# Attention of a sandwich layer on 32x32 strips: scores of 32 queries by 48 keys in TensorE column groups, VectorE turns, GpSimd subtraction

## The chip, the cores and the metric

One Trainium2 chip; the program runs on all 8 of its cores, each on its own 1024 of the 8192 tokens (with 8 more on either side). The metric is the device time in microseconds of the slowest core. The kernel before takes 664.39 us, the median of 3 runs (663.62 to 664.91). Engines: PE is TensorE, DVE VectorE, ACT ScalarE, POOL GpSimd, SP SyncE.

## What is computed

```python
x = x + layernorm(attn(layernorm(x)))       # x: 8192 x 2048, 32 heads of 64
x = x + layernorm(ffn(layernorm(x)))
# attn: q, k, v = x @ qkv_w.T ; s = (q @ k.T) * 64**-0.5
#       m[i, j] = (8 - |i-j|/2) / 8  for i-8 <= j < i+8, else 0
#       p = softmax(where(m != 0, s * m, -inf)) ; out = (p @ v) @ proj_w.T + proj_b
# ffn:  out = (layernorm(x) @ sign(weight).T) * max|weight| * gamma + beta
```

A query sees 16 keys, its own neighbourhood. So the scores are a narrow band, and each core needs only its own tokens and 8 on either side.

## The kernel before

A core first normalizes its tokens and turns them (lnT, features on partitions), then multiplies by the weights of the values (L592, the V stage; the 16 halo tokens in column groups, L608), then runs the attention stage, then the tail: output projection and feed-forward layer (L700), with the second layer norm and the residuals on the other engines.

The attention stage is a software pipeline over 64 steps, four to a phase. A phase is one pair of heads (16 phases). In each step TensorE's queue holds 20 of the phase's 80 projection matmuls (`qk`, L614: five groups of 16, two of 512 query columns and three of 347 or 346 key columns, into three banks in turn) and between them one step of attention: two `scores` matmuls of 128 queries by 2 x 144 keys (L647; the keys lie in KTz, padded with zeros so that both heads share a matmul), five turns of the normalized weights into a PSUM bank (`transposes`, L655 and L656; the fifth takes the 16 end keys of four strips), and the `values` matmuls (L668, and L670 for the end keys with Vt).

The other engines, per step: VectorE multiplies scores by the mask (`mask`, L1006), takes the maximum (L1083) and the reciprocal of the sum (L1072), copies queries, half of the keys and half of the outputs out of PSUM, and takes the largest weight of one strip of the next layer in every other step (`amax`, L1022). GpSimd adds the mask's bias (`bias`, L478), multiplies by the reciprocal (L532, L534) and issues the loads: `load_strip` (L470) brings one of the two weight strips of a later phase, in steps 1 and 2 of four, at the head of the step. ScalarE takes the exponent of each of four strips with the maximum as its bias and the sum as its second output (L893), copies the turned weights out of PSUM (L880, L882), the other half of keys and outputs, and takes signs of the next layer's weights (`sign`, L822).

Strips of Q and K weights have four slots, two phases' worth: `load_strip(n)` waits until the phase two before its own has been projected. SyncE loads the next layer's weights in 32 strips (fwstage, L417), each as soon as `sign` and `amax` have used the one two before it. At step 64 GpSimd waits for the last projection group and issues the last two blocks of the output projection's weights (Wp, L474) and three smaller loads. TensorE, meanwhile, has 112 matmuls of the first seven tail groups (`early` and `lead`) that need only the first two blocks or the third; the eighth group needs the fourth.

```python
    order = lead + rest + ffn                     # lead: 8 groups, the last two need Wp blocks 2 and 3
    if G == STEPS:                                # GpSimd, behind the stage
        g_.wait_ge(group_mm, 5 * STEPS // 4)
        load_proj(2)
        load_proj(3)
```

Of the kernel before, what the change touches and what calls it, by code (L numbers as in the profile page):

```python
# [20 lines left out]
NT = 8  # L21
TOK = OWN + 2 * HALO
KWIN = 144
KG = 347
SW = NT * KWIN
PSTEP = 5 * 128
# [9 lines left out]
STEPS = 64  # L36
LAG_S = 3
LAG_T = LAG_S + 3
QUERIES = 2 * KWIN
# [22 lines left out]
def build_program():  # L62
# [34 lines left out]
    rolled = place("rolledb", 128, BF16, at_small + 256)  # L97
# [26 lines left out]
    Vt = place("Vt", 16 * 4 * 128, BF16, at_f + 24576)  # L124
    KTz = place("KTz", 4 * TOK, BF16, at_f + 40960)
    pstrip = place("pstrip", 2 * PSTEP, BF16, at_f + 49280)
    vhal = place("vhal", NB, F32, at_f + 60032, rows=64)
    QT = place("QT", 2 * OWN, BF16, at_f + 51840)
    tstrip = place("tstrip", 12 * KWIN, F32, at_f + 55936)
    ptbuf = place("ptbuf", 8 * 128, BF16, at_f + 62848)  # L130
    ptail = place("ptail", 2 * 64, BF16, at_f + 64896)
# [16 lines left out]
    Vt4 = Vt[:].rearrange("p (h s c) -> p h s c", s=4, c=128)  # L148
# [7 lines left out]
    tbank = banks[5][:].bitcast(BF16)  # L156
    obank = banks[6]
# [53 lines left out]
    def v_end(ng, b, h2):  # L211

        p0 = 32 * (2 * (b % 2) + h2)
        return Vt4[p0:p0 + 16, 4 * ng:4 * ng + 4, b // 2, 64 * h2:64 * h2 + 64]
# [18 lines left out]
    k_evv = sem("k_evacuated_v")  # L233
    k_evs = sem("k_evacuated_s")
# [4 lines left out]
    maxed = sem("maxed")  # L239
    exped = sem("exped")  # L240
    recip = sem("recip")
    normed = sem("normed")
    p_tr = sem("p_transposed")
    p_ev = sem("p_evacuated")
    o_mm = sem("o_mm")
    o_evv = sem("o_evacuated_v")
    o_evs = sem("o_evacuated_s")
# [16 lines left out]
    def ts(g):  # L264
        return tstrip[:, (g % 3) * 4 * KWIN:(g % 3 + 1) * 4 * KWIN]

    def ts3(g):
        return ts(g).rearrange("p (u c) -> p u c", c=KWIN)

    def pu(g):  # L270
        return pstrip[:, (g % 2) * PSTEP:(g % 2) * PSTEP + 512].rearrange("p (u c) -> p u c", c=128)

    def p_ends(g):

        return pstrip[:, (g % 2) * PSTEP + 512:(g % 2 + 1) * PSTEP]

    def pt(g):
        return ptbuf[:, (g % 2) * 512:(g % 2 + 1) * 512]

    def pt_end(g, i):  # L280

        return ptail[64 * i:64 * i + 64, (g % 2) * 64 + 32 * i:(g % 2) * 64 + 32 * i + 32].rearrange(
            "p (h c) -> p h c", c=16)

    def window(mask_, g, i):
        b = 2 * (g % 4) + i
        return mask_[:, b * KWIN:(b + 1) * KWIN][:, None, :].broadcast_to([128, 2, KWIN])

    def neg_max(g):
        return soft[:, (g % 4) * 12:(g % 4) * 12 + 4]  # L290

    def total(g):
        return soft[:, (g % 4) * 12 + 4:(g % 4) * 12 + 8]

    def rtotal(g):
        return soft[:, (g % 4) * 12 + 8:(g % 4) * 12 + 12]

    def done_groups(G, half):

        return [n for n in range(5 * STEPS // 4) if step(G) and (16 * n + 15) // 10 == 2 * G + half]  # L300

    def o_out(g, h2):
        ph, i = divmod(g, 4)
        return (attnT[h2 * 64:h2 * 64 + 64, ph * OWN + 256 * i:ph * OWN + 256 * i + 256]
                .rearrange("p (b c) -> p b c", c=128),
                obank[h2 * 64:h2 * 64 + 64, :].rearrange("p (b h c) -> p b h c", h=2, c=128)[:, :, h2, :])
# [10 lines left out]
    def att_strip(G):  # L317

        kc, odd = divmod(G - 11, 4)
        i = 2 * kc + odd // 2  # L320
        return i if kc >= 0 and odd % 2 == 0 and i < ATT_STRIPS else None
# [9 lines left out]
    early = [(i, kc) for i in range(4) for kc in range(14)]  # L331

# [68 lines left out]
    with nc.Block() as blk:  # L401
# [51 lines left out]
        def _(g_):  # L453
# [22 lines left out]
            def bias(g, i):  # L476
                g_.wait_ge(masked, 2 * g + i + 1)
                g_.tensor_add(ts3(g)[:, 2 * i:2 * i + 2, :], ts3(g)[:, 2 * i:2 * i + 2, :],  # L478
                              window(maskb, g, i)).then_inc(biased, 1)
# [16 lines left out]
            for n in range(len(V_ITEMS)):  # L496
# [13 lines left out]
                if 1 <= vt < 8:  # L510
                    g_.wait_ge(*v_evacuated(n))
                    for h2 in range(2):
                        g_.tensor_copy(v_end(ng, vt - 1, h2), VTOK4[0:16, 4 * ng:4 * ng + 4, vt, 64 * h2:64 * h2 + 64]  # L513
                                       ).then_inc(vt_made, 1)
            g_.wait_ge(mask_in[1], 16)
            g_.wait_ge(vt_made, 56)
            for G in range(STEPS + LAG_T):
                g, r_ = G - LAG_S, G - LAG_S - 2
                if step(G) and G % 4 in (1, 2) and 1 <= G // 4 < 15:
                    load_strip(2 * (G // 4 + 1) + G % 4 - 1)  # L520
# [7 lines left out]
                if step(r_):  # L528
                    g_.wait_ge(recip, r_ + 1)
                    if r_ >= 2:  # L530
                        g_.wait_ge(p_tr, r_ - 1)
                    g_.tensor_mul(p_ends(r_).rearrange("p (u c) -> p u c", c=32)[:, :, 0:16], ts3(r_)[:, :, 128:KWIN],  # L532
                                  rtotal(r_)[:, :, None].broadcast_to([128, 4, 16]))
                    g_.tensor_mul(pu(r_), ts3(r_)[:, :, 0:128],  # L534
                                  rtotal(r_)[:, :, None].broadcast_to([128, 4, 128])).then_inc(normed, 1)
                if step(g):
                    bias(g, 0)
                    bias(g, 1)
# [21 lines left out]
        def _(t):  # L560
# [53 lines left out]
            def qk(n0, n1):  # L614
                for n in range(n0, n1):
# [3 lines left out]
                    if kc == 0:  # L619
# [4 lines left out]
                        else:  # L624
                            p0, g0 = divmod(gg - 3, 5)
                            if groups[g0][0]:
                                t.wait_ge(k_evv, 3 * p0 + k_through[g0])
                                t.wait_ge(k_evs, 3 * p0 + k_through[g0])
# [9 lines left out]
            def scores(g, i):  # L638
                ph, b = g // 4, 2 * (g % 4) + i
                t.wait_ge(q_ev, 2 * ph + b // 4 + 1)  # L640
                t.wait_ge(k_evv, 3 * ph + (128 * b + KWIN - 1) // KG + 1)
                t.wait_ge(k_evs, 3 * ph + (128 * b + KWIN - 1) // KG + 1)
                if 2 * g + i >= 2:
                    t.wait_ge(masked, 2 * g + i - 1)
                elif i == 0:
                    t.wait_ge(*v_evacuated(31))
                t.matmul(sbanks[i][:, 0:QUERIES], qt(ph)[:, 128 * b:128 * b + 128],  # L647
                         ktz(ph)[:, :, 128 * b:128 * b + KWIN], start=True, stop=True).then_inc(score_mm, 1)

            def transposes(g):  # L650
                t.wait_ge(normed, g + 1)
                if g:
                    t.wait_ge(p_ev, g)
                for u in range(4):
                    t.transpose(tbank[:, u * 128:u * 128 + 128], pu(g)[:, u, :], ident[:])  # L655
                last = t.transpose(tbank[:, 512:640], p_ends(g), rolled[:])  # L656
# [632 lines left out]
```

## Time and profile before

| | |
|---|---|
| median of 3 runs | 664.39 us (663.62 to 664.91) |
| span of the profiled execution, slowest core (1) | 661.5 us |
| spans of all cores | 658.1 to 661.5 us |
| TensorE busy | 621.4 us (94%) |
| VectorE busy | 412.8 us (62%) |
| ScalarE busy | 340.2 us (51%) |
| GpSimd busy | 244.2 us (37%) |

A span runs from a core's first to its last instruction; the time of a run has the launch and the end around it. Busy is the time in which an engine has some instruction at work; matmuls overlap, so a row of TensorE has the start of a group of matmuls and a length that ends with the last one's result, some 0.17 us after its last column has gone in. How far two groups' starts lie apart is therefore a better measure than their lengths.

### The profile page before, as it was taken

How to read it: one execution, taken by the hardware profiler on the slowest of the kernel's cores; microseconds unless marked ns; L12 is line 12 of the kernel's file. 1: busy time of each engine (PE TensorE's matmuls, PEld its weight loads, DVE VectorE, ACT ScalarE, POOL GpSimd, SP SyncE). 2: the span in 40 equal slices, each digit the busy share in tenths (PEclk: the TensorE clock that was granted, in tenths of full speed). 3: DMA queues.
4: the chain of work that ended last, by engine and by line, in shares of the span. 5: the costliest groups of instructions: out<-in, count | busy, mean ns of one | idle time of the engine just before them, and what ended most of it. 6: DMA issues, size and time to landing. Idle time of an engine off the chain costs nothing.

```text
span 661.5 us, 12799 instructions; the slowest of 8 cores (658.1 to 661.5 us)
## 1 busy us (share of the span) xinstructions
PE 621.4 (94%) x3664; PEld 330.6 (50%) x3664; DVE 412.8 (62%) x798; ACT 340.2 (51%) x1016; POOL 244.2 (37%) x394
## 2 busy tenths in 40 slices
PE   0799999999999999999999999899999999999990
PEld 0544444445666666666666666444444444444440
DVE  5975100203667777777777777532888884776766
ACT  3352000101778888888888888812544341424344
POOL 6112132122766777766676776700010010000000
PEclk9999999999999999999999999999999999999996
DMA  7999959920346666565566663795768869547465
GB/s 218 266 242 228 159 90 154 169 49 1 65 96 122 118 121 125 127 128 129 128 128 123 123 125 82 128 162 167 212 191 240 202 191 355 126 127 221 161 174 207
DMA packets 35028, 102.24 MB, mean 155 GB/s; under 512 B 18946, under 2 KB 18946, under 8 KB 28674
## 3 DMA queue, kind: packets, MB, share of 16 engines
q0 software_dynamic: 10944, 67.11, 45.2%
q1 hardware_dynamic: 24018, 34.31, 20.8%
q8 instruction: 33, 0.54, 0.3%
q14 instruction: 33, 0.27, 0.2%
HBM read 114.00 MB, written 16.78 MB: 198 GB/s over the span
## 4 chain that ended last, share of the span: by engine, by line
PE 81%; DMA 10%; DVE 3%; issue 2%; ACT 2%; POOL 0%; DVEq 0%; ACTq 0%; POOLq 0%
PE bank L631 33%; PE bank L700 26%; PE bank L592 14%; DMA xbuf<-x_shard 5%; DMA Wp<-proj_wt 5%; PE bank L647 2%; PE bank L655 2%; PE bank L668 2%; ACT junk L919 1%; DVE bnst L963 1%; ACT fbuf L925 1%; PE bank L608 1%; DVE fbuf L1103 1%; PE bank L656 0%; DVE fbuf L1204 0%
## 5 line engine op out<-in xcount | busy, mean ns | idle before, releaser
L631 PE MATMUL bank<-lnT,wbf 128*128 128x512 bf16 (+2 forms) x1280 | 248.4, 338 | 0.0
L631 PEld LDWEIGHTS bank<-lnT,wbf 128*128 128x128 bf16 x1280 | 122.8, 98 | 83.6
L893 ACT ACTIVATE tstrip<-tstrip,soft 128x144 f32<-128x144 f32 x256 | 103.0, 403 | 37.4 <-DVE soft L1083 36.5
L478 POOL TENSOR_TENSOR tstrip<-tstrip,maskb 128x288 f32<-128x288 f32 x128 | 93.3, 730 | 75.0 <-DVE tstrip L1006 74.8
L700 PE MATMUL bank<-Wp,attnT 128*128 128x512 bf16 x512 | 112.9, 379 | 1.5 <-DMA Wp<-proj_wt 1.0
L592 PE MATMUL bank<-vwbf,lnT 128*128 128x512 bf16 x512 | 112.9, 381 | 0.0
L700 PE MATMUL bank<-Wf,attnT 128*128 128x512 fp8e4 x512 | 110.7, 379 | 0.0
L1006 DVE TENSOR_TENSOR tstrip<-bank,maskm 128x288 f32<-128x288 f32 x128 | 58.1, 454 | 49.5 <-PE bank L647 48.0
L700 PEld LDWEIGHTS bank<-Wf,attnT 128*128 128x128 bf16 x512 | 50.1, 98 | 60.4
L700 PEld LDWEIGHTS bank<-Wp,attnT 128*128 128x128 bf16 x512 | 49.6, 98 | 60.5 <-issue 2.4
L592 PEld LDWEIGHTS bank<-vwbf,lnT 128*128 128x128 bf16 x512 | 49.9, 98 | 59.4 <-issue 1.4
L534 POOL TENSOR_TENSOR pstrip<-tstrip,soft 128x512 bf16<-128x512 f32 x64 | 66.6, 1041 | 0.0
L513 POOL COPY Vt<-VTOK 16x256 bf16<-16x256 bf16 x56 | 22.0, 392 | 95.4 <-ACT VTOK L807 50.7
L1000 DVE CAST VTOK<-bank 128x512 bf16<-128x512 f32 x16 | 10.9, 686 | 69.5 <-PE bank L592 69.5
L548 POOL DMA_DIRECT2D y_scratch<-abuf x8 | 4.4, 548 | 124.3 <-DVE abuf L1190 124.3
L807 ACT CAST VTOK<-bank 128x512 bf16<-128x512 f32 x16 | 9.4, 587 | 77.9 <-PE bank L592 77.9
L893 ACT ACTIVATION_READ_ACCUMULATOR tstrip<-tstrip,soft 128x1 f32 x256 | 47.8, 187 | 0.0
L1083 DVE TENSOR_REDUCE soft<-tstrip 128x4 f32<-128x576 f32 x64 | 47.4, 740 | 0.0
L880 ACT COPY ptbuf<-bank 128x512 bf16<-128x512 bf16 x64 | 37.5, 586 | 12.4 <-PE bank L656 11.2
L1022 DVE TENSOR_REDUCE amaxc<-fwstage 128x1 f32<-128x1024 f32 x32 | 38.5, 1209 | 5.2 <-DMA fwstage<-ffn_wt 5.2
L647 PE MATMUL bank<-KTz,QT 128*128 128x288 bf16 x128 | 36.6, 286 | 0.0
L822 ACT ACTIVATE Wf<-fwstage 128x1024 fp8e4<-128x1024 f32 x32 | 33.1, 1041 | 5.9 <-DMA fwstage<-ffn_wt 5.9
(109 smaller groups left out, 683.8 us busy)
## 6 DMA issues: line engine op xcount, KB each, us to landing
fwstage<-ffn_wt SPq DMA_DIRECT2D x32, 512.0 KB, 6.5
wbf<-qk_strips POOLq DMA_DIRECT2D x32, 512.0 KB, 6.7
xbuf<-x_shard POOLq DMA_DIRECT2D x8, 1024.0 KB, 17.6
Wp<-proj_wt POOLq DMA_DIRECT2D x4, 2048.0 KB, 33.7
xre<-x_shard POOLq DMA_DIRECT2D x8, 1024.0 KB, 8.1
y_scratch<-abuf POOLq DMA_DIRECT2D x8, 1024.0 KB, 5.0
ybuf<-y_scratch SPq DMA_DIRECT2D x8, 1024.0 KB, 8.3
out<-fbuf POOLq DMA_DIRECT2D x7, 1024.0 KB, 10.1
```

The lines of the kernel that those rows point to most:

```text
L478: g_.tensor_add(ts3(g)[:, 2 * i:2 * i + 2, :], ts3(g)[:, 2 * i:2 * i + 2, :], window(maskb, g, i)).then_inc(biased, 1)
L534: g_.tensor_mul(pu(r_), ts3(r_)[:, :, 0:128], rtotal(r_)[:, :, None].broadcast_to([128, 4, 128])).then_inc(normed, 1)
L592: last = t.matmul(vbanks[n % 4][:], lnT[:, kc * TOK + 128 * vt:kc * TOK + 128 * vt + 128], vwbf[:, (ng % 2) * FULLW + kc * NB:(ng % 2) * F ...
L631: last = t.matmul(qkbanks[gg % 3][:, 0:wd], wslot(2 * ph + is_k)[:, kc * 128:(kc + 1) * 128], lnT[:, kc * TOK + c0:kc * TOK + c0 + wd], st ...
L647: t.matmul(sbanks[i][:, 0:QUERIES], qt(ph)[:, 128 * b:128 * b + 128], ktz(ph)[:, :, 128 * b:128 * b + KWIN], start=True, stop=True).then_i ...
L700: last = t.matmul(bank(i), attnT[:, kc * OWN + 128 * t_:kc * OWN + 128 * t_ + 128], rhs, start=(kc == 0), stop=(kc == 15))
L822: s.activation(fw_sign(i), fw_slot(i), AF.Sign, saturate=False).then_inc(signed, 1)
L880: s.copy(pt(h), tbank[:, 0:512])
L893: last = s.activation(ts3(m)[:, u, :], ts3(m)[:, u, :], AF.Exp, bias=neg_max(m)[:, u:u + 1], accum_out=total(m)[:, u:u + 1])
L1006: v.tensor_mul(ts3(g)[:, 2 * i:2 * i + 2, :], sbanks[i][:, 0:QUERIES].rearrange("p (h c) -> p h c", c=KWIN), window(maskm, g, i)).then_inc ...
L1022: v.reduce_max(amaxc[:, i:i + 1], fw_slot(i), axis=AX.X, apply_absolute_value=True).then_inc(amaxed, 1)
L1083: v.reduce_max(neg_max(m), ts3(m), axis=AX.X, negate=True).then_inc(maxed, 1)
```

## The change

The attention stage runs in 32 steps, two to a phase, each of 40 projection matmuls and 8 units (4 blocks of 128 queries, 2 heads). A block is cut into four strips of 32 queries, which lie on four quarters of the partitions; a strip is scored against its own 48 keys.

- TensorE: 16 `scores` matmuls a step (32 queries by 2 x 48 keys), each on 32 columns of the array; no turns; `values` in 16 matmuls of 128 columns and 4 of 64, also on 32 columns each, directly behind the scores. Outputs go to two banks in turn.
- VectorE: `mask`, maximum, sum and reciprocal once a step for 8 units of 48; the turns by 11 instructions on 32x32 blocks (`turn_main`, `turn_rest`); no copies of queries, keys or outputs.
- GpSimd: `bias`, then `lower` (subtracts the maximum) and, a step later, `normalize`. Of the two strips' loads one comes in even steps behind `lower`, one in odd steps behind `normalize`. `normalize` of step 30 stands ahead of the Wp loads.
- ScalarE: one exponent a step, without bias and sum; all copies of queries, keys and outputs.
- SyncE: unchanged. One strip of the next layer is taken in each of 27 steps.

```diff
-STEPS = 64
-LAG_S = 3
-LAG_T = LAG_S + 3
+STEPS = 32
+LAG_S = 1
+LAG_V = LAG_S + 2
+UNITS = 8
...
+            def lower(g):
+                g_.wait_ge(maxed, g + 1)
+                g_.tensor_add(ts3(g), ts3(g), neg_max(g)[:, :, None].broadcast_to([128, UNITS, SKEY])
+                              ).then_inc(lowered, 1)
+
+            def normalize(g):
+                g_.wait_ge(recip, g + 1)
+                if g >= 2:
+                    g_.wait_ge(pt_made, g - 1)
+                g_.tensor_mul(pc(g)[:, :, 0:SKEY], ts3(g),
+                              rtotal(g)[:, :, None].broadcast_to([128, UNITS, SKEY])).then_inc(normed, 1)
...
+            for G in range(STEPS + LAG_V):
+                g, r_ = G - LAG_S, G - LAG_S - 1
+                if step(r_):
+                    normalize(r_)
+                if step(G) and G % 2 == 1 and 1 <= G // 2 < 15:
+                    load_strip(2 * (G // 2 + 1) + 1)
                 if G == STEPS:
-                    g_.wait_ge(group_mm, 5 * STEPS // 4)
+                    g_.wait_ge(group_mm, 5 * STEPS // 2)
                     load_proj(2)
                     load_proj(3)
...
                 if step(g):
-                    bias(g, 0)
-                    bias(g, 1)
+                    bias(g)
+                    lower(g)
+                if step(G) and G % 2 == 0 and 1 <= G // 2 < 15:
+                    load_strip(2 * (G // 2 + 1))
...
+            def scores(g):
+                ph, half = divmod(g, 2)
+                t.wait_ge(q_ev, g + 1)
+                t.wait_ge(k_ev, 3 * ph + 2 + half)
+                if g >= 2:
+                    t.wait_ge(masked, g - 1)
...
+                for b4 in range(4):
+                    for j in range(4):
+                        c0 = 512 * half + 128 * b4 + SUB * j
+                        last = t.matmul(sbank(g)[SUB * j:SUB * j + SUB, b4, :, :], qt(ph)[:, c0:c0 + SUB],
+                                        ktz(ph)[:, :, c0:c0 + SKEY], start=True, stop=True)
+                last.then_inc(score_mm, 1)
...
+                for b4 in range(4):
+                    for c in range(4):
+                        t.matmul(out[SUB * c:SUB * c + SUB, b4, :],
+                                 VTOK4[:, ph, 4 * half + b4, SUB * c:SUB * c + SUB],
+                                 pt(g)[:, 2 * b4 + c // 2, :], start=(b4 == 0), stop=False)
+                for c in range(4):
+                    last = t.matmul(out[SUB * c:SUB * c + SUB, :, 112:128], Vt4[:, ph, half, SUB * c:SUB * c + SUB],
+                                    pt_ends(g)[:, c // 2, :, 16:32], start=False, stop=True)
                 last.then_inc(o_mm, 1)
...
-                if step(h):
-                    transposes(h)
                 between(0)
                 if step(g):
-                    scores(g, 0)
-                between(1)
-                between(2)
-                if step(g):
-                    scores(g, 1)
-                between(3)
+                    scores(g)
                 if step(h):
                     values(h)
+                between(1)
...
+            for G in range(STEPS + LAG_V):
+                m, o = G - LAG_S, G - LAG_V
+                if step(G):
+                    qk_copy(5 * (G // 2) + 2 * (G % 2))
                 if step(o):
                     s.wait_ge(o_mm, o + 1)
-                    dst, src = o_out(o, 1)
-                    s.copy(dst, src).then_inc(o_evs, 1)
...
+                    dst, src = o_out(o)
+                    s.copy(dst, src).then_inc(o_ev, 1)
+                if step(G):
+                    qk_copy(5 * (G // 2) + (3 if G % 2 else 1))
+                    if G % 2:
+                        qk_copy(5 * (G // 2) + 4)
                 if step(m):
...
+                    s.wait_ge(lowered, m + 1)
+                    s.activation(ts3(m), ts3(m), AF.Exp).then_inc(exped, 1)
                 if att_strip(G) is not None:
                     sign(att_strip(G))
...
+            def turn_main(g):
+
+                v.wait_ge(normed, g + 1)
+                if g >= 2:
+                    v.wait_ge(o_mm, g - 1)
+                for j in range(4):
+                    rows = slice(SUB * j, SUB * j + SUB)
+                    v.transpose(pt(g)[rows, :, SUB * j:SUB * j + SUB], pc(g)[rows, :, 0:SUB])
+
+            def turn_rest(g):
+
+                for j in range(3):
+                    v.transpose(pt(g)[SUB * (j + 1):SUB * (j + 2), :, SUB * j:SUB * j + SUB],
+                                pc(g)[SUB * j:SUB * j + SUB, :, SUB:2 * SUB])
+                for b4 in range(4):
+                    last = v.transpose(pt_ends(g)[SUB * b4:SUB * b4 + SUB, :, b4, :],
+                                       pc(g)[96:128, 2 * b4:2 * b4 + 2, SUB:2 * SUB])
+                last.then_inc(pt_made, 1)
...
+            for G in range(STEPS + LAG_V):
+                g, r_ = G - LAG_S, G - LAG_S - 1
+                if step(g):
+                    mask(g)
                 if step(r_):
...
+                    turn_main(r_)
                 if step(g):
...
+                    v.wait_ge(biased, g + 1)
+                    v.reduce_max(neg_max(g), ts3(g), axis=AX.X, negate=True).then_inc(maxed, 1)
+                if step(r_):
+                    turn_rest(r_)
                 if step(g):
...
+                    v.wait_ge(exped, g + 1)
+                    then(v.reduce_sum(total(g), ts3(g), axis=AX.X))
+                    v.reciprocal(rtotal(g), total(g)).then_inc(recip, 1)
                 if att_strip(G) is not None:
                     amax(att_strip(G))
```

## Rows read from the trace of the kernel before

**Rows 1.** Timeline of TensorE, steady step: start us, us, engine, line, operation, tiles, count
```profile
250.14 1.64 PE L631 MATMUL bank<-lnT,wbf 128*128 128x347 bf16 x10
251.61 0.29 PE L647 MATMUL bank<-KTz,QT 128*128 128x288 bf16 x1
251.74 0.90 PE L631 MATMUL bank<-lnT,wbf 128*128 128x347 bf16 x5
252.48 0.38 PE L668 MATMUL bank<-ptbuf,VTOK 128*128 128x256 bf16 x2
...
253.00 0.91 PE L631 MATMUL bank<-lnT,wbf 128*128 128x347 bf16 x5
```

**Rows 2.** Timeline of TensorE, start and end of the stage, and the tail's resumption
```profile
145.64 11.95 PE L631 MATMUL bank<-lnT,wbf 128*128 128x512 bf16 x65
...
414.67 0.38 PE L668 MATMUL bank<-ptbuf,VTOK 128*128 128x256 bf16 x2
...
449.08 13.11 PE L700 MATMUL bank<-Wp,attnT 128*128 128x512 bf16 x60 [0.95 <-DMA Wp<-proj_wt]
```

**Rows 3.** GpSimd's timeline at the seam, and the chain that ended last (start, length)
```profile
415.51 1.12 POOL L474 DMA_DIRECT2D Wp<-proj_wt  x2
...
416.10 32.63 DMA Wp<-proj_wt
```

**Rows 4.** TensorE's timeline around the halos: a window of 20 ns, then the whole
```profile
115.86 0.38 PE L592 MATMUL bank<-vwbf,lnT 128*128 128x512 bf16 x1
116.16 0.39 PE L608 MATMUL bank<-vwbf,lnT 128*16 128x512 bf16 x4
...
116.16 1.90 PE L608 MATMUL bank<-vwbf,lnT 128*16 128x512 bf16 x32
118.00 1.69 PE L592 MATMUL bank<-vwbf,lnT 128*128 128x512 bf16 x7
```

**Rows 5.** Groups by line, VectorE: busy us, mean ns of one, idle before, releaser
```profile
L1006 DVE TENSOR_TENSOR tstrip<-bank,maskm 128x288 f32<-128x288 f32 x128 | 58.1, 454 | 49.5 <-PE bank L647 48.0 <-POOL pstrip L534 1.0
L1083 DVE TENSOR_REDUCE soft<-tstrip 128x4 f32<-128x576 f32 x64 | 47.4, 740 | 0.0
L1022 DVE TENSOR_REDUCE amaxc<-fwstage 128x1 f32<-128x1024 f32 x32 | 38.5, 1209 | 5.2 <-DMA fwstage<-ffn_wt 5.2
L1000 DVE CAST VTOK<-bank 128x512 bf16<-128x512 f32 x16 | 10.9, 686 | 69.5 <-PE bank L592 69.5
L1057 DVE COPY rolledb<-identb 128x112 bf16<-128x112 bf16 x1 | 0.2, 184 | 0.0
```

**Rows 6.** Groups by line, GpSimd
```profile
L478 POOL TENSOR_TENSOR tstrip<-tstrip,maskb 128x288 f32<-128x288 f32 x128 | 93.3, 730 | 75.0 <-DVE tstrip L1006 74.8
L534 POOL TENSOR_TENSOR pstrip<-tstrip,soft 128x512 bf16<-128x512 f32 x64 | 66.6, 1041 | 0.0
```

**Rows 7.** Groups by line, ScalarE
```profile
L893 ACT ACTIVATE tstrip<-tstrip,soft 128x144 f32<-128x144 f32 x256 | 103.0, 403 | 37.4 <-DVE soft L1083 36.5
L822 ACT ACTIVATE Wf<-fwstage 128x1024 fp8e4<-128x1024 f32 x32 | 33.1, 1041 | 5.9 <-DMA fwstage<-ffn_wt 5.9
L816 ACT CAST KTz<-bank 64x347 bf16<-64x347 f32 (+1 forms) x48 | 21.4, 447 | 13.1 <-PE bank L631 12.8
```

**Rows 8.** Strip loads (wbf), 160 to 395 us: core 1 (28 loads), then core 0
```profile
DMA to landing us min/median/max: 6.1/6.5/8.0
...
DMA to landing us min/median/max: 5.0/5.5/6.3
```

**Rows 9.** TensorE's timeline at the start, and windows at the end (PEclk: granted clock)
```profile
22.03 1.86 PE L569 MATMUL bank<-identb,lnbf 128*128 128x128 bf16 x16 [2.57 <-DVE lnT L981]
...
25.40 1.22 PE L569 MATMUL bank<-identb,lnbf 128*128 128x128 bf16 x16
...
646.00:650.00 4.00, 0.08 (x1) 0.00 (x0) 3.90 (x7) 4.00 (x8) 0.00 (x0) 1.00 0.54 227
650.00:654.00 4.00, 0.00 (x0) 0.00 (x0) 3.15 (x12) 2.99 (x7) 0.53 (x1) 0.55 0.63 260
```

More of the change, by code:

```diff
@@ L22 @@
 TOK = OWN + 2 * HALO
-KWIN = 144
 KG = 347
-SW = NT * KWIN
-PSTEP = 5 * 128
+SUB = 32
+SKEY = SUB + 2 * HALO
+SW = NT * SKEY
 NEG = -1.0e30
@@ L280, in pt_end, with ts4 @@
[L280 to L287, printed above, removed]
+        n = UNITS * SKEY
+        return tstrip[:, (g % 2) * n:(g % 2 + 1) * n].rearrange("p (u c) -> p u c", c=SKEY)
+    def ts4(g):
+        return ts3(g).rearrange("p (b h) c -> p b h c", h=2)
@@ L289, in neg_max, with sbank @@
+    def sbank(g):
+        return sbanks[g % 2][:, 0:UNITS * SKEY].rearrange("p (b h c) -> p b h c", h=2, c=SKEY)
     def neg_max(g):
-        return soft[:, (g % 4) * 12:(g % 4) * 12 + 4]
+        return soft[:, (g % 2) * 24:(g % 2) * 24 + 8]
     def total(g):
-        return soft[:, (g % 4) * 12 + 4:(g % 4) * 12 + 8]
+        return soft[:, (g % 2) * 24 + 8:(g % 2) * 24 + 16]
     def rtotal(g):
-        return soft[:, (g % 4) * 12 + 8:(g % 4) * 12 + 12]
-    def done_groups(G, half):
-        return [n for n in range(5 * STEPS // 4) if step(G) and (16 * n + 15) // 10 == 2 * G + half]
@@ L317, in att_strip @@
     def att_strip(G):
-        kc, odd = divmod(G - 11, 4)
-        i = 2 * kc + odd // 2
-        return i if kc >= 0 and odd % 2 == 0 and i < ATT_STRIPS else None
+        return G - 5 if 0 <= G - 5 < ATT_STRIPS else None
     lead = [("p", t_, ng) for t_, ng in ((0, 0), (0, 1), (1, 0), (1, 1), (2, 0), (2, 1), (0, 2), (0, 3))]
@@ L650, in transposes @@
[L650 to L656, printed above, removed]
-                last.then_inc(p_tr, 1)
+            def scores(g):
+                ph, half = divmod(g, 2)
+                t.wait_ge(q_ev, g + 1)
+                t.wait_ge(k_ev, 3 * ph + 2 + half)
+                if g >= 2:
+                    t.wait_ge(masked, g - 1)
+                elif g == 0:
+                    t.wait_ge(*v_evacuated(31))
+                for b4 in range(4):
[4 more added lines that the diff above has]
+                last.then_inc(score_mm, 1)
@@ L659, in values @@
             def values(g):
-                ph = g // 4
-                t.wait_ge(p_ev, g + 1)
+                ph, half = divmod(g, 2)
+                t.wait_ge(pt_made, g + 1)
                 if g == 0:
-                    t.wait_ge(vt_made, 56)
-                else:
-                    t.wait_ge(o_evv, g)
-                    t.wait_ge(o_evs, g)
-                for i in range(2):
-                    t.matmul(obank[:, i * 256:i * 256 + 256], VTOK4[:, ph, 2 * (g % 4) + i, :],
-                             pt(g)[:, i * 256:i * 256 + 256], start=(i == 0), stop=False)
@@ L670, in values @@
-                last = t.matmul(obank[:].rearrange("p (u c) -> p u c", c=128)[:, :, 112:128], Vt4[:, ph, g % 4, :],
-                                ptail[:, (g % 2) * 64:(g % 2) * 64 + 64], start=False, stop=True)
+                    t.wait_ge(vt_made, 28)
+                elif g >= 2:
+                    t.wait_ge(o_ev, g - 1)
+                out = obanks[g % 2][:].rearrange("p (b c) -> p b c", c=128)
+                for b4 in range(4):
[3 more added lines that the diff above has]
+                                 pt(g)[:, 2 * b4 + c // 2, :], start=(b4 == 0), stop=False)
@@ L991, in v_copy @@
                         rows = slice(32 * i, 32 * i + 2 * HALO)
-                        for h2 in range(2):
-                            cols = slice(64 * h2, 64 * h2 + 64)
-                            last = v.tensor_add(v_end(ng + i, 7, h2),
-                                                vbanks[n % 4][rows, :].rearrange("p (h c) -> p h c", c=128)[:, :, cols],
-                                                vhal[rows, :].rearrange("p (h c) -> p h c", c=128)[:, :, cols])
+                        last = v.tensor_add(v_end(ng + i, 7),
+                                            vbanks[n % 4][rows, :].rearrange("p (h c) -> p h c", c=128),
+                                            vhal[rows, :].rearrange("p (h c) -> p h c", c=128))
                     last.then_inc(v_evv, 1)
```

209 lines of the change are left out of this document (64 added, 145 removed).

## The prediction

> **What bounds the kernel now.** I read TensorE's timeline first, one steady step of the attention stage [rows 1]: projection matmuls, scores, projections, then values and turns, each starting where the one before lets it, with no idle time. In the stage the order of TensorE's queue is the time. Ten 347-column projections take 1.47 us (250.14 to 251.61), so 0.147 each; 60 of 512 columns take 13.11 us less the last one's tail, so 0.216 each [rows 2]. One phase (16 of them) has 32 of 512 and 48 of 347 columns: 6.91 + 7.06 = 13.97 us, 223.5 in all. Between them one scores matmul costs 0.13 us (251.61 to 251.74) and one set of values and turns 0.52 (252.48 to 253.00) [rows 1]. 61 steps with scores and 58 with values fall inside the stage: 15.9 + 30.2 = 46.1, together 269.6. The stage runs from 145.64 to 414.67, 269.0 [rows 2]. So the account closes, and 46 us of 269 are attention work on TensorE.
>
> Next comes the seam to the tail. GpSimd issues the last two blocks of Wp at 415.51, 0.84 us behind the stage's end; the second lands at 448.73, 33.2 us after that issue [rows 3], and TensorE goes on at 449.08, 0.95 us late [rows 2]. It had 112 tail matmuls (24.2 us) and the rest of the attention in that stretch. So the seam is bounded by this transfer, and what counts is when it is issued.
>
> **TensorE's part of the change.** Removed: in 64 steps 128 score matmuls, 320 turns, 192 value matmuls. Added: in 32 steps 16 score matmuls of 96 columns and 16 + 4 value matmuls of 128 and 64 columns, each on 32 columns of the array. The only rows with column groups are those of the halos (L608): four of them start within 20 ns, and 32 of 512 columns take eight rounds of 0.216 [rows 4]. So I cost four as one. At 0.42 ns a column plus 2 ns: scores 4 x 0.043 = 0.17, values 4 x 0.056 + 0.03 = 0.25. Entering and leaving shows there too: 115.86 + 0.216 = 116.08, but the groups begin at 116.16; 116.16 + 8 x 0.216 = 117.89, but full-array work resumes at 118.00 [rows 4]. That is 0.2 us for both ways, once a step, since values stand directly behind scores. In the stage: 31 x (0.17 + 0.20) + 29 x 0.25 = 18.7 where 46 were, and the stage takes 223.5 + 18.7 = 242.2: **-26.8 us**, a step 7.56.
>
> If the four did not overlap at all, the columns alone would be 16 x 0.043 + 16 x 0.056 + 4 x 0.03 = 1.7 us a step, and nothing would be gained; [rows 4] speak against it. The Trainium skill (TensorE: Matmul & The Clock Gate, "Wait — 56ns, not 53.3ns?") says that starts never come closer than about 25 ns, however few the columns. By this 36 matmuls would fill 0.9 us a step. The trace disagrees between column groups, with four starts in 20 ns [rows 4].
>
> **VectorE.** It loses the copies of Q and K and half of the outputs, and gets the turns and the sum. A step: mask of 384 values 0.55 (0.454 for 288, 0.686 for 512, so 1.04 ns a value), maximum and sum 0.54 each (0.740 for 576, less 192 x 1.04 ns), reciprocal 0.14 (a reduction's fixed part), amax 1.21 [rows 5]. A 32x32 turn is in no row. Lower bound, a small SBUF copy: 0.18 for 112 columns, about 0.22 for 256. Upper bound, two passes over the data: 0.14 + 2 x 0.27 = 0.67. I take one pass, as a reduction does, since it is a stream over as many values: 0.41 for the seven turns of 256, 0.21 for the four of 64, 3.7 us. The Trainium skill (VectorE: DVE Perf Modes, "The three transpose paths") gives 311 ns for 128x128, from which I estimate 0.44 and 0.24, 4.1 us a step, still inside the step. VectorE then has 3.0 + 3.7 = 6.7 us, and some 0.3 of waiting for the exponent, against 7.56: covered, by 0.5 us only.
>
> **GpSimd and ScalarE.** GpSimd per step: bias, subtraction, normalization, each about 0.86 (384 lies between 288 at 0.73 and 512 at 1.04) [rows 6], and one load issue: 3.2 us. ScalarE per phase: six half-copies of K at 0.45, two of Q and two of outputs at about 0.6, two exponents at about 0.58 (between 144 at 0.40 and 1024 at 1.04), two signs at 1.04 [rows 7]: 8.3 of 15.1 us. Its nearest deadline: before an odd step's scores it copies K's second group behind a sign, by my count 0.4 us ahead of need; past that TensorE waits. Neither engine is full. Edits ahead of the stage (larger zeroing on VectorE, halved end copies) lie where VectorE idles 69.5 us for TensorE [rows 5]; without that cover some 1.5 us.
>
> **The load that is moved.** Each phase's two weight strips are issued by GpSimd, and now stand behind its new waits. The first comes after the subtraction. From a score's start: scores and last result 0.35, mask 0.65, then VectorE's four turns 1.65 (the bias runs beside them), maximum 0.55, subtraction 1.0 with handovers: about 4.2. It is wanted where the next phase begins: rest of the even step 0.45 + 2.94, the odd step 7.6, so 11.1 after that start. That leaves 6.9 us from issue to landing. The second strip, behind the normalization (about 7.2), has until 11.1 + 3.45: 7.4. On this core these strips took 6.1 to 8.0, median 6.5; on core 0 5.0 to 6.3 [rows 8]. In the new order a strip of the next layer is nearly always in flight beside them, so I take 7.3 to 7.9 for the slow core, and TensorE waits some 0.4 us in each of the 14 phases that load: **+5.6** (bounds 0 and 0.9 x 14 = 12.6).
>
> **The seam.** At step 32 GpSimd's queue has a normalization ahead of the Wp loads. It waits for the reciprocal, that for the exponent, and ScalarE runs this exponent only behind K's last group, which is the stage's end. So: last result 0.17, two copies 0.9, exponent 0.58, sum 0.54, reciprocal with its wait 0.25, normalization 0.86, handovers 0.2: issue 3.5 us behind the stage's end where it was 0.84: **+2.6**. TensorE has the same 112 matmuls and less attention, so it idles some 8 us ahead of the landing. At the end of the trace the granted clock is 1.00 (2.4 GHz) to 650 and 0.55 on average over the next four us, on its way to 1.2 GHz, TensorE having run its last matmul at the start of the window before; at the start, 16 transposes take 1.86 us in the run that begins at 22.03, and 1.22 at 25.40 [rows 9]. A fall and some 3.5 us at half rate cost **+1.8** (bounds 0 and 2).
>
> **Sum.** -26.8 + 5.6 + 2.6 + 1.8 = -16.8. Against the profiled execution, whose span is 661.5, that is 644.7. The median of the runs, 664.39, is 2.9 above the span (launch and end lie around it), so 647.5.
>
> **Rivals.** (1) The strips land in time, as the unhindered ones of [rows 8] would: without the 5.6, 642. For it: four or more tenths of slack at 6.5 us. Against: what flies beside them.
> (2) VectorE becomes the bound. Its step is 2.8 (the sum above less overlaps) + 8T + 0.42, T being one turn of 256; it passes 7.56 at T = 0.54. At 0.55 to 0.6 the time is 650 to 660. For it: eleven instructions on 32 partitions, each in another quarter of them. Against: a reduction's pace [rows 5].
> (3) Slower: the same mechanism, with the turn filling and draining in two passes. From T = 0.63 the step is 8.3 us, what the gain left can pay (22.4 us over 30 steps), and at 0.67 it is 8.6, so 1.03 x 30 - 22.4 = +8.5: 673.
> (4) Small matmuls do not start closer than some 25 ns: 0.9 in place of 0.42 a step, +14.4, with the strips then in time: 657. The page named above has this; [rows 4] are against it.
>
> **How the numbers follow.** The forecast with 0.2 to 0.9 us of strip waits a phase (645 to 655) 0.40; rival 1 (639 to 645) 0.25; rival 2 (648 to 660) 0.13; rival 3 (above 664) 0.14; rival 4 (653 to 661) 0.05; between 661 and 666 0.03. The range from 639 to 660 leaves out rival 3 and little else. A measurement of this kernel can tell about 0.2%, 1.3 us, from no change: faster 0.83, same 0.03, slower 0.14.
>
> **What would show it.** Right: projections and inserts without idle time over the stage, a stage near 242 to 250 us, score and value matmuls in groups of four with starts a few ns apart, turns of about 0.41 us, short waits of TensorE for the wbf transfer at the start of a phase, the Wp issue 3 to 4 us behind the last projection and some 8 us of TensorE idle ahead of its landing. Wrong: TensorE waiting each step for VectorE's turns or for K's copies, turns over 0.55 us, starts of score matmuls 25 ns or more apart, or a Wp landing not 33 us from its issue.

## The result and the profile after

The changed kernel is slightly slower: its ratio to the kernel before is 1.006 (1.0034 to 1.0086), some 668 us against 663.92, where 647.5 was forecast. In two of its six runs, at 680.91 and 755.86 us, some cores ran at a lower granted clock, as also happens to the kernel before, and such runs are left out here and below. The profiled execution took 669.58 us with a span of 668.0, against 661.5 before. All lines of this section are of core 1, the slowest in both profiles; the cores differ more than before (650.1 to 668.0 against 658.1 to 661.5).

TensorE's timeline of the changed kernel, two steady steps (start us, us, engine, line, operation, tiles, array rows*columns, shape, count), is the counterpart of [rows 1]:

```profile
178.65 0.35 PE L644 MATMUL bank<-KTz,QT 128*32 128x96 bf16 x16
178.83 0.40 PE L658 MATMUL bank<-ptbuf,VTOK 128*32 128x128 bf16 x16
179.06 0.20 PE L662 MATMUL bank<-ptail,Vt 128*32 128x64 bf16 x4
179.19 6.91 PE L626 MATMUL bank<-lnT,wbf 128*128 128x347 bf16 x40
186.03 0.35 PE L644 MATMUL bank<-KTz,QT 128*32 128x96 bf16 x16
186.27 0.41 PE L658 MATMUL bank<-ptbuf,VTOK 128*32 128x128 bf16 x16
186.49 0.21 PE L662 MATMUL bank<-ptail,Vt 128*32 128x64 bf16 x4
186.64 7.43 PE L626 MATMUL bank<-lnT,wbf 128*128 128x512 bf16 x40
194.00 0.35 PE L644 MATMUL bank<-KTz,QT 128*32 128x96 bf16 x16
```

This is what was forecast. From 178.65 to 194.00 is one phase: 15.35 us; before it was 17.1 (13.97 of projections and four times 0.26 + 0.52). Attention costs 0.54 us in one step (178.65 to 179.19) and 0.61 in the next (186.03 to 186.64). Over the stage the gain should have been large. But the windows over the whole stage say (us, busy time of each engine with its instructions, granted clock, DMA share, GB/s), after and then before:

```profile
145.05:418.38 273.33, 254.47 (x2358) 140.58 (x2356) 202.04 (x473) 118.37 (x212) 93.82 (x121) 0.97 0.51 105
```

```profile
145.64:414.67 269.03, 269.03 (x1865) 166.22 (x1863) 189.75 (x404) 208.83 (x782) 178.49 (x269) 1.00 0.53 107
```

The stage takes 4.3 us more. TensorE is busy 14.6 us less and idles 18.9 us where it idled none, and its granted clock is 0.97 where it was 1.00. Its waits in the profile after (who waited, for what: us in total, times, longest):

```profile
PE bank L626 <- DMA wbf<-qk_strips: 18.0, 9, 3.7
...
PE bank L687 <- DMA Wp<-proj_wt: 5.1, 1, 5.1
PE bank L658 <- DVE ptail L996: 3.1, 2, 2.8
```

Nine waits for weight strips make 18.0 us. Which strip it is, and why each wait brings the next, stands in the chain that ended last, read between 217 and 255 us (start, length, what):

```profile
217.14 0.78 POOL pcomp L479
217.92 9.96 DMA wbf<-qk_strips
...
228.13 1.22 PE bank L626 x4
229.35 0.47 PE bank L644 x16
...
230.39 0.42 DVE ptbuf L988
...
232.18 0.55 DVE soft L1054
...
235.14 0.56 DVE soft L1059
...
236.22 0.78 POOL pcomp L479
236.99 9.42 DMA wbf<-qk_strips
...
246.66 0.75 PE bank L626 x4
...
254.11 0.78 POOL pcomp L479
254.89 10.89 DMA wbf<-qk_strips
```

It closes on itself. GpSimd issues the phase's second strip behind the normalization (pcomp, L479). When it lands, TensorE runs four projections and the scores; VectorE then does turns, maximum, sum and reciprocal, GpSimd normalizes, and only behind that the next second strip is issued. One round is the landing time plus 9.1 us (236.99 - 217.92 - 9.96) or 8.5 (254.89 - 236.99 - 9.42), the longer one where TensorE's clock is lower (below). A phase cannot be shorter than this round, and without it a phase is 15.4 us. So what a landing takes over some 6.9 us is paid in full, and each wait shifts all that follows. The second strips of the 14 phases land in 5.8 to 10.9 us, with a median of 9.0; eight of the nine that are waited for take 9.0 to 10.9.

The granted clock falls behind the longer of these waits. Windows over the waits that end at 228.13 and 266.02:

```profile
226.00:229.00 3.00, 0.87 (x4) 0.43 (x4) 0.00 (x0) 0.14 (x1) 0.00 (x0) 0.88 0.56 169
229.00:232.00 3.00, 3.00 (x46) 1.78 (x45) 2.04 (x5) 0.59 (x1) 0.91 (x1) 0.55 0.02 8
232.00:236.00 4.00, 4.00 (x27) 2.48 (x26) 3.74 (x12) 2.93 (x6) 1.36 (x2) 1.00 0.17 20
...
266.00:269.00 3.00, 2.98 (x43) 1.64 (x44) 1.08 (x3) 0.59 (x1) 0.39 (x1) 0.50 0.11 42
```

After a wait of 2.73 us the clock is 0.55 over the next 3 us, after one of 3.71 us 0.50, which is the lower level of 1.2 GHz; the four projections that take 0.75 us at 246.66 take 1.22 at 228.13. What a fall costs shows between the end of a wait and the next step's scores:

```profile
237.75 0.35 PE L644 MATMUL bank<-KTz,QT 128*32 128x96 bf16 x16
...
284.20 0.75 PE L626 MATMUL bank<-lnT,wbf 128*128 128x347 bf16 x4 [1.24 <-DMA wbf<-qk_strips]
...
292.32 0.35 PE L644 MATMUL bank<-KTz,QT 128*32 128x96 bf16 x16
```

That is 8.12 us from 284.20, at the full clock, and 9.62 from 228.13. Five of the nine waits are followed by such a fall (9.50 to 9.75 us), which makes 7.5 us. So the stage is: 245.1 as it runs with the strips in time (measured below), 18.0 of strip waits, 0.8 of a wait that the profile puts down to Q's copy, together 263.9, and 7.5 for the lower clock, 271.4. Most of the other 1.9 us is the 0.17 between the last column and the last result, which a row of waiting leaves out, ten times. The 0.8 is a tenth wait of the same kind: it ends at 209.68, 0.25 us behind the landing of a second strip, as the wait at 228.13 does (217.92 + 9.96 = 227.88).

At the seam GpSimd's rows and TensorE's resumption answer to [rows 2, 3]:

```profile
421.31 0.83 POOL L479 TENSOR_TENSOR pcomp<-tstrip,soft 128x384 bf16<-128x384 f32 x1 [2.50 <-DVE soft L1060]
422.08 1.12 POOL L464 DMA_DIRECT2D Wp<-proj_wt  x2
...
455.21 7.01 PE L687 MATMUL bank<-Wp,attnT 128*128 128x512 bf16 x20 [5.12 <-DMA Wp<-proj_wt]
```

The span's 6.5 us more are: stage end 3.7 later (418.38 against 414.67), 2.4 more from there to the resumption (36.83 against 34.41), and 0.4 more in the rest (212.8 against 212.4).

### The profile page after: what moved, and what is told of

Its sections match the earlier page's. It is cut to its first block, busy times and chain, and to the rows that moved or that the text cites. A ratio compares the mean times of both kernels' runs of the same rounds, so it can differ in the third digit from the quotient of the medians.

```text
span 668.0 us, 11785 instructions; the slowest of 8 cores (650.1 to 668.0 us)
## 1 busy us (share of the span) xinstructions
PE 607.0 (91%) x4176; PEld 303.2 (45%) x4176; DVE 430.1 (64%) x873; ACT 238.5 (36%) x392; POOL 143.9 (22%) x206
## 4 chain that ended last, share of the span: by engine, by line
PE 49%; DMA 23%; DVE 12%; issue 9%; ACT 5%; POOL 1%; DVEq 0%; ACTq 0%; POOLq 0%
PE bank L626 18%; PE bank L588 14%; PE bank L687 14%; DMA wbf<-qk_strips 11%; DMA Wp<-proj_wt 5%; DMA vwbf<-v_w 3%; DMA xre<-x_shard 3%; DVE ptbuf L988 2%; ACT fbuf L900 2%; ACT junk L894 2%; DVE ptbuf L993 2%; DVE ptail L996 1%; DVE fbuf L1076 1%; DVE bnst L938 1%; PE bank L644 1%
## 5 line engine op out<-in xcount | busy, mean ns | idle before, releaser
L626 PE MATMUL bank<-lnT,wbf 128*128 128x512 bf16 (+2 forms) x1280 | 237.2, 345 | 18.8 <-DMA wbf<-qk_strips 18.0
L988 DVE STREAM_TRANSPOSE ptbuf<-pcomp 32x256 bf16<-32x256 bf16 x128 | 55.5, 434 | 2.5 <-POOL pcomp L479 1.2
L979 DVE TENSOR_TENSOR tstrip<-bank,maskm 128x384 f32<-128x384 f32 x32 | 17.8, 557 | 60.4 <-PE bank L644 59.4
L468 POOL TENSOR_TENSOR tstrip<-tstrip,maskb 128x384 f32<-128x384 f32 x32 | 29.1, 908 | 69.0 <-DVE tstrip L979 69.0
L993 DVE STREAM_TRANSPOSE ptbuf<-pcomp 32x256 bf16<-32x256 bf16 x96 | 41.8, 436 | 1.9
L865 ACT CAST attnT<-bank 128x512 bf16<-128x512 f32 x32 | 18.8, 586 | 67.0 <-PE bank L662 67.0
L479 POOL TENSOR_TENSOR pcomp<-tstrip,soft 128x384 bf16<-128x384 f32 x32 | 26.4, 824 | 73.4 <-DVE soft L1060 73.4
L797 ACT CAST KTz<-bank 64x347 bf16<-64x347 f32 (+1 forms) x48 | 21.3, 443 | 58.6 <-PE bank L626 58.1
L513 POOL COPY Vt<-VTOK 16x512 bf16<-16x512 bf16 x28 | 16.9, 605 | 100.6 <-ACT VTOK L788 54.9
L472 POOL TENSOR_TENSOR tstrip<-tstrip,soft 128x384 f32<-128x384 f32 x32 | 26.5, 827 | 42.0 <-DVE soft L1054 40.6
L1067 DVE SCALAR_TENSOR_TENSOR abuf<-bank,projb 128x512 f32<-128x512 f32 x32 | 21.4, 686 | 21.8 <-PE bank L687 21.8
```

The lines of the kernel that those rows point to most:

```text
L468: g_.tensor_add(ts4(g), ts4(g), window(maskb, g)).then_inc(biased, 1)
L472: g_.tensor_add(ts3(g), ts3(g), neg_max(g)[:, :, None].broadcast_to([128, UNITS, SKEY])).then_inc(lowered, 1)
L479: g_.tensor_mul(pc(g)[:, :, 0:SKEY], ts3(g), rtotal(g)[:, :, None].broadcast_to([128, UNITS, SKEY])).then_inc(normed, 1)
L626: last = t.matmul(qkbanks[gg % 3][:, 0:wd], wslot(2 * ph + is_k)[:, kc * 128:(kc + 1) * 128], lnT[:, kc * TOK + c0:kc * TOK + c0 + wd], st ...
L797: s.copy(ktz(ph)[0:64, 0, c0:c0 + wd], qkbanks[gg % 3][0:64, 0:wd])
L988: v.transpose(pt(g)[rows, :, SUB * j:SUB * j + SUB], pc(g)[rows, :, 0:SUB])
```

## Experiments

The times of the last five runs are of one execution each.

**Both strips ahead of the normalization.** If the second strip's place is the cause, moving the two loads to the head of the even step must bring the whole forecast gain.

```diff
             for G in range(STEPS + LAG_V):
                 g, r_ = G - LAG_S, G - LAG_S - 1
+                if step(G) and G % 2 == 0 and 1 <= G // 2 < 15:
+                    load_strip(2 * (G // 2 + 1))
+                    load_strip(2 * (G // 2 + 1) + 1)
                 if step(r_):
                     normalize(r_)
-                if step(G) and G % 2 == 1 and 1 <= G // 2 < 15:
-                    load_strip(2 * (G // 2 + 1) + 1)
...
-                if step(G) and G % 2 == 0 and 1 <= G // 2 < 15:
-                    load_strip(2 * (G // 2 + 1))
```

> The changed kernel with both weight strips of a phase issued by GpSimd at the head of the even step, ahead of the normalization, some 8 and 11 us earlier than in the changed kernel. Theory 1 (the second strip is issued too late, behind the normalization, and TensorE waits for it; the falls of the granted clock follow from those waits): no waits for wbf, granted clock 1.00 through the stage, stage 245 to 247 us (16 phases of 15.4) in place of 273, time 643 to 646. Rival A (the shorter stage asks more of the DMA engines than they give, wherever the loads are issued): strips land over 12 us after their issue, TensorE still waits, time above 655. Rival B (the clock falls because the column groups leave the array emptier): no waits, but the granted clock still falls in the stage, time 650 to 656.

The profiled execution took 645.43 us, another 643.98. The stage (core 6, the slowest), and the landing of its 24 strips between 190 and 365 us:

```profile
146.50:391.60 245.10, 243.41 (x2324) 138.18 (x2355) 202.07 (x473) 118.15 (x212) 94.94 (x121) 1.00 0.63 117
```

```profile
DMA to landing us min/median/max: 6.7/8.8/12.4
```

No wait for a strip is left, the clock is 1.00 throughout, and the stage is 28 us shorter. The strips of this core land no sooner after their issue, rather later (median 8.8, up to 12.4; on core 1 the second ones take 7.6 to 9.6); only the issue is earlier, and no longer tied to the scores. So the transfer's own length is not what has to be mended.

**The same, and Wp's loads ahead of the last normalization.** It prices the seam.

```diff
+                if G == STEPS:
+                    g_.wait_ge(group_mm, 5 * STEPS // 2)
+                    load_proj(2)
+                    load_proj(3)
...
                 if step(r_):
                     normalize(r_)
-                if G == STEPS:
```

> As e1, and at step 32 the Wp loads stand ahead of the normalization. Theory 1, with the seam set by the time at which this transfer is issued: the issue comes 0.3 to 0.8 us behind the stage's end in place of 3.7, the landing 33 us behind it as before, time 2.5 to 3 us below e1, 640 to 643. Rival (the seam is set by the attention's last steps): same time as e1.

641.94 us, the median of three, ratio to the kernel before 0.967 (0.9652 to 0.9686): it beats both kernels. GpSimd's row on the slowest core (6), and TensorE's waits there:

```profile
392.69 1.13 POOL L464 DMA_DIRECT2D Wp<-proj_wt  x2 [0.27 <-issue]
```

```profile
PE bank L687 <- DMA Wp<-proj_wt: 5.7, 1, 5.7
```

The stage ends at 391.99, so the issue is 0.70 behind it, as 0.84 was before [rows 3]. Against the run above, 2.0 to 3.5 us came back, about the 2.6 that the prediction charged for the later issue. TensorE still idles for this transfer, since the tail's ready work is done sooner.

**The next layer's strips made small.** Each second strip is issued next to a strip of the next layer (217.92 and 218.12 in the profile after). Here 25 of the 32 next-layer strips bring 16 columns only; what they should have brought is left out. The order of the loads is that of the changed kernel.

```diff
-                q.dma_start(out=fw_slot(i), in_=fw_strip(i)).then_inc(fw_in[i % 2], 16)
+                w = 16 if 2 <= i < 27 else HS
+                q.dma_start(out=fw_slot(i)[:, 0:w], in_=fw_strip(i)[:, 0:w]).then_inc(fw_in[i % 2], 16)
```

> The changed kernel, loads of Q and K where they are, but 25 of the next layer's 32 strip loads in the stage bring 16 of 1024 columns (so most of that layer's weights are left out of the computation). Theory 1 (the second strip is late only because a strip of the next layer is issued 0.2 us behind it and shares the DMA engines): it lands in about 6 us, as it did in the two phases without such a load, no waits over 0.5 us, stage 245 to 248, time 643 to 648. Rival (the two strips of one phase hinder each other, or other cores' traffic does): landing 8 us and more, waits as before, time above 660.

645.22 us. On the slowest core (4) the waits for strips, and the landing of 22 strips between 190 and 365 us:

```profile
PE bank L627 <- DMA wbf<-qk_strips: 1.3, 1, 1.3
```

```profile
DMA to landing us min/median/max: 5.3/6.1/8.4
```

On core 1 the second strip issued at 220.0 lands in 6.9 us, where the one at 217.9 of the changed kernel took 10.0. That is the limit that the loop sets, and so the waits are nearly gone. The landing of 9 to 11 us thus needs the next layer's 512 KB beside it, and the loop turns the 2 to 4 us over its limit into time. That the two strips of a phase hinder each other is not enough for it. But the other cores' strips are small here too, so whether it is the core's own second transfer or the traffic of all eight is not shown.

**The kernel before with its second strip late.** Is it the place alone? The old kernel, second strip issued between the two biases of a phase's fourth step, two steps later than it was.

```diff
-                if step(G) and G % 4 in (1, 2) and 1 <= G // 4 < 15:
-                    load_strip(2 * (G // 4 + 1) + G % 4 - 1)
+                if step(G) and G % 4 == 1 and 1 <= G // 4 < 15:
+                    load_strip(2 * (G // 4 + 1))
...
                     bias(g, 0)
+                    if step(G) and G % 4 == 3 and 1 <= G // 4 < 15:
+                        load_strip(2 * (G // 4 + 1) + 1)
                     bias(g, 1)
```

> The kernel before, with the second strip of a phase issued two steps later, between the two bias additions of a phase's last step, so that its margin of 4 to 5 us is gone. No column groups. Theory 1: TensorE waits 0.5 to 2 us a phase for wbf and the granted clock falls behind some of these waits; stage 280 to 300 us, time 675 to 700. Rival B (clock falls belong to the column groups): waits, but granted clock 1.00 in the stage.

672.92 us, 8.8 more than the kernel before beside it. The slowest core's (7) waits and stage:

```profile
PE bank L633 <- DMA wbf<-qk_strips: 7.7, 14, 1.2
```

```profile
147.90:426.70 278.80, 271.10 (x1863) 165.14 (x1862) 190.24 (x403) 208.60 (x780) 178.93 (x269) 1.00 0.49 103
```

The place costs time in the old kernel too, 14 short waits, one a phase. But I had also expected falls of the clock, and with waits of 1.2 us at most it stayed at 1.00. So whether the falls need long waits or the column groups was left open here, and the last run takes it up.

**The second strip 2.7 us sooner.** A dose between the changed kernel and the first run: both strips stand behind the subtraction, still tied to the scores, but with a limit of 9.6 us in place of 6.9.

```diff
-                if step(G) and G % 2 == 1 and 1 <= G // 2 < 15:
-                    load_strip(2 * (G // 2 + 1) + 1)
...
                 if step(G) and G % 2 == 0 and 1 <= G // 2 < 15:
                     load_strip(2 * (G // 2 + 1))
+                    load_strip(2 * (G // 2 + 1) + 1)
```

> The changed kernel, with one load moved: the second strip of a phase is issued right behind the first one (in the even step, behind the subtraction) in place of behind the odd step's normalization, about 2.7 us sooner. Its limit from issue to landing goes from about 7.1 to 9.8 us. My theory (the second strip is issued too late for what its transfer takes beside the next layer's strip, and each wait passes itself on): with landings of 8 to 10 us only a few waits of under 1 us are left, the granted clock stays at 1.00 in nearly all of the stage, the stage takes 246 to 251 us (273 in the changed kernel, 245 with both strips ahead of the normalization) and the kernel 644 to 651 us. The rival (the waits come from the order on GpSimd as such: a strip behind anything that waits for the scores goes late with them, however early in the step) expects waits as before behind most phases, a stage over 255 and a time over 655 us.

647.64 us. On the slowest core (0):

```profile
PE bank L625 <- DMA wbf<-qk_strips: 1.6, 4, 0.6
```

```profile
147.30:395.60 248.30, 246.40 (x2356) 137.40 (x2355) 201.77 (x472) 118.16 (x212) 93.77 (x121) 1.00 0.51 116
```

2.7 us of issue time are worth 25 us of the stage. Three of the four waits left are for the first strip, which with the second right behind it lands in 5.8 to 7.5 us on this core, and in 5.0 to 6.4 in the changed kernel. The rival, that any strip behind the scores goes late with them, falls: it goes late only past the limit.

**The main turns twice.** The prediction saw VectorE covered by half a microsecond a step. Here, on top of the second run, each step's four main turns are done a second time into a spare buffer.

```diff
+                for j in range(4):
+                    rows = slice(SUB * j, SUB * j + SUB)
+                    v.transpose(pdum[rows, :].rearrange("p (u c) -> p u c", c=SUB), pc(g)[rows, :, 0:SUB])
```

> The kernel with both strips and the Wp loads ahead of the normalization (642.2 us, stage 245.2), and the four main turns of each step done a second time into a spare buffer: 4 x 0.434 = 1.74 us more on VectorE in each of 32 steps; nothing else differs. It measures how much room VectorE has. In that kernel VectorE idles 0.64 us a step ahead of the mask. My theory (VectorE's step is its own sum, and the prediction's cover of half a microsecond is about right): the step grows by 1.74 - 0.64 = 1.1 us, TensorE then waits for turns or its scores bank, the stage takes about 279 us and the kernel some 676 (665 to 685). The rival (the turns have more room than this idle time shows, because VectorE may run a step behind): a stage under 255 and a time under 652 us.

679.66 us, and the stage is 282.5 us (core 0), 37.3 more, so 1.2 a step, the lower clock behind its longer waits included (0.98 over the stage). TensorE waits in every second step, in the timeline and in the chain:

```profile
208.88 0.35 PE L645 MATMUL bank<-KTz,QT 128*32 128x96 bf16 x16 [2.71 <-ACT KTz L799]
```

```profile
204.63 0.56 DVE soft L1058
205.32 0.84 POOL tstrip L473
206.68 1.04 ACT Wf L807
...
208.19 0.45 ACT KTz L799
208.64 0.24 issue
208.88 0.35 PE bank L645 x16
```

The extra turns delay the maximum, and with it the subtraction and ScalarE's exponent; behind that stand a sign (Wf) and the copies of K that the next scores want. Of 1.74 us added, 1.2 show: VectorE has about half a microsecond of room, some more if the clock's part is taken off, as the prediction had it, and the path by which it would be late is through ScalarE's queue.

**The kernel before, its second strip later still.** Behind the second bias of the fourth step, 1.6 us later than above; full-array work, with no column group in the stage.

```diff
                     bias(g, 0)
-                    if step(G) and G % 4 == 3 and 1 <= G // 4 < 15:
-                        load_strip(2 * (G // 4 + 1) + 1)
                     bias(g, 1)
+                    if step(G) and G % 4 == 3 and 1 <= G // 4 < 15:
+                        load_strip(2 * (G // 4 + 1) + 1)
```

> The kernel before, without any part of the change in the computation; the second strip of each phase is issued behind the second bias of the fourth of the phase's four steps, about 1.6 us later than in the run with it between the two biases, whose waits were 1.2 us at most and whose granted clock stayed at 1.00. Waits of about 2 to 3 us are to be expected at the middle of each phase, in full-array work, with no column groups anywhere in the stage. If the falls of the granted clock follow from waits of that length, they show here too, behind many of the waits (0.5 to 0.9 over the next 3 or 4 us), and the time goes to 690 to 715 us: 672.9 plus 14 x 1.6 = 695, and up to some 20 more for the lower clock. If they belong to waits in a stage with column groups, the clock stays at 1.00 and the time is 690 to 697 us.

711.85 us. On the slowest core (1), waits, one of them in the timeline, and the windows around it:

```profile
PE bank L633 <- DMA wbf<-qk_strips: 28.8, 11, 3.6
```

```profile
184.32 0.75 PE L633 MATMUL bank<-lnT,wbf 128*128 128x347 bf16 x4 [2.73 <-DMA wbf<-qk_strips]
```

```profile
182.00:185.40 3.40, 1.08 (x12) 0.89 (x13) 0.86 (x2) 0.11 (x2) 2.56 (x4) 1.00 0.60 93
185.40:188.80 3.40, 3.40 (x16) 1.87 (x14) 1.54 (x3) 1.23 (x5) 0.72 (x1) 0.50 0.68 135
188.80:192.00 3.20, 3.20 (x29) 2.27 (x27) 1.50 (x5) 2.43 (x12) 1.57 (x4) 1.00 0.00 0
```

A wait of 2.73 us, then 0.50, with no column groups. With the first run, where column groups run at 1.00 throughout, this settles that the falls come with the long waits. On the eight cores of this profile none of the 59 waits in the stage that were shorter than 1.95 us was followed by a fall, and 32 of the 53 others were; in the profile after it is none of the 38 under 1.83 us, and 23 of the other 30. In the run with the turns done twice they come behind waits of 2.2 to 2.7 us for ScalarE, so it need not be a transfer that TensorE waits for. Three more waits on core 1 of this run, put down to Q's copy (5.4 us), end 0.24 us behind the landing of a strip, so all 14 phases wait. Moving a load by 1.6 us cost 39 us, 34 of them in the stage (313.1 against 278.8), since waits, loop and clock add up as they do in the changed kernel.

## Why the prediction was wrong, point by point

- **The account of the stage before, and TensorE's part: right.** A forecast of 242.2 for the stage without waits stands against 245.1 measured. The 2.9 is the insert: with scores, values and switching it was put at 0.62 a step, and 0.72 fits (15.41 a phase less 13.97, halved); 31 times 0.10 is 3.1. Sixteen scores lie within 0.18 us (178.65 to 178.83), 11 ns each. So the Trainium skill's floor of about 25 ns between starts (TensorE: Matmul & The Clock Gate, "Wait — 56ns, not 53.3ns?") does not hold between column groups, and that rival fell.
- **VectorE: right.** Turns took 434 ns for 256 columns and 239 for 64, where 0.41 and 0.21 were taken. The estimate of 0.44 and 0.24 from the Trainium skill (VectorE: DVE Perf Modes, "The three transpose paths") was the better one. Its eleven turns add to 4.0 us, where the prediction wrote 4.1. Both rivals on VectorE fell. Groups by line of the profile after, answering to [rows 5]:

```profile
L988 DVE STREAM_TRANSPOSE ptbuf<-pcomp 32x256 bf16<-32x256 bf16 x128 | 55.5, 434 | 2.5 <-POOL pcomp L479 1.2
L996 DVE STREAM_TRANSPOSE ptail<-pcomp 32x64 bf16<-32x64 bf16 x128 | 30.5, 239 | 1.7
```

- **The load that is moved: this step failed.** The place was right, and the limit nearly so (7.4 us by the prediction, 6.9 by the loop; its own terms, 0.45 + 2.94 + 7.6, add to 11.0 and not 11.1, which gives 7.25). The landing was mis-sized: 7.3 to 7.9 us against a median of 9.0 and up to 10.9. I took the median of [rows 8] and added about a microsecond for the next layer's strip in flight beside it. But [rows 8] are both strips of a phase together, under another order, and with a next-layer strip issued 0.2 us behind it the second strip takes a third to a half more, as the run with small strips shows. Nor was such a strip new: from the third loading phase on the kernel before issues one 1.1 us behind the second strip, which on core 1 then lands in 6.7 to 8.0 us. In the changed kernel it comes 0.9 us sooner; whether this alone makes the difference no run shows. The upper bound of 12.6 for the waits came from the same rows (0.9 in 14 phases), so the range missed them too: 18.0 measured, 18.8 with the tenth wait.
- **What follows a wait was left out.** The price per phase was right in form, landing less limit, since the loop passes each one on. But the clock stood in the sum at the seam alone, where TensorE was seen to idle 8 us. That it also falls behind waits of 2 to 4 us inside the stage was not in the sum, nor among the rivals: about 7.5 us.
- **The slower rival was another one.** A time above the kernel before was given to VectorE's turns alone. By the same working, long landings in the loop are a rival on the slower side, and the point from which it decides could be worked out: the gain of 22.4 that is left behind the seam's cost is 1.6 us for each of 14 phases, so it is spent from a landing of some 9 us on, against the limit of 7.4. It needed the question how long a landing can get, and not how long it was.
- **The seam: right in size.** Issue 3.70 behind the stage's end (3.5 forecast), landing 32.9 later (33.2 before). TensorE idles 5.1 us ahead of the landing and 8.7 in all from the stage's end to there, where some 8 were forecast. The fall of the clock is there, 0.70 over 458 to 462, but of the 1.8 charged only 0.4 is left at the end of the trace.

The sum with the strips in time was rival 1's: 642, against 643.98 and 645.43 for the run that makes it so.

What stays open: why the landings differ between cores (the stage takes some 259 to 273 us on the eight), and what decides which wait is followed by a fall of the clock, since not each one of about 2 us is, and one of 3.36 us (core 7 of the last run) was not.

## What to carry to other kernels

When a load is put behind a step that itself depends on what the load feeds, write the loop down: issue, landing, the work that it releases, and back to the issue. If that sum comes near the length of the pipeline's period, each microsecond of landing beyond it is paid in every round, and the load's place in the queue decides the change, not the arithmetic that it was about. And size a landing by what will be in flight beside it in the new order, with the longest one as the bound, not by the median of the old one.

## What the runs showed of the hardware

- A strip of 512 KB (as written; it is read as 1 MB of f32) issued by GpSimd on core 1 lands in 5.2 us ahead of the next layer's load, in 6.9 with 8 KB beside it (another strip just before), and in 10.0 with another 512 KB issued 0.2 us behind it on SyncE's queue.
- Waits of 2.7 and 3.7 us inside a stage that is otherwise full were followed by a granted clock of 0.55 and 0.50 over the next 3 us; the four matmuls behind the first took 1.22 us in place of 0.75. Fourteen waits of up to 1.2 us left it at 1.00, as did every wait under 1.8 us in the stage of the changed kernel and of the last run.
- Matmuls on 32 columns of the array run four at a time, sixteen of 96 columns in 0.18 us. Of the 0.72 us a step that scores and values add, their own columns explain 0.44; the other 0.28 is put down to the passage between column groups and the full array, by what is left over.
